# First graph layer of an eight-stage graph and expert network: the row scale applied at the copies instead of to the matrix, first loads and one-hots reordered, more dummy matmuls

### What is the reference?

```python
x1, x2 = inputs @ emb_1, inputs @ emb_2            # inputs = layernorm(x), emb 512x128
sim = softmax(leaky_relu(x1 @ x2.T, 0.2), axis=-1)
vals = edge_vals * sim[edge_row, edge_col]
normalize = segment_sum(vals, edge_row)[:, None]
alpha, beta = exp(alpha_p), exp(beta_p)
denom = beta + normalize * alpha + alpha
for _ in range(5):
    sp = segment_sum(vals[:, None] * out[edge_col], edge_row)
    out = (inputs * beta + (sp + out) * alpha) / denom
x = x + out
```

### Which lines change?

The embeddings (side) are loaded from SyncE's queue instead of ScalarE's. The dummies ahead of the first transposes go from 14 to 17 and BRIDGE["l1g"] from 6 to 9. VectorE normalises x after the first group of dst one-hots, no longer after that of dst and src; ScalarE scales 3 tiles ahead of the copies of the transposed x, 5 behind them, and the last 8 behind both copies of x1 and x2. The matrix is no longer scaled before it is transposed: V = weights * exp + total * I goes to the transpose, ScalarE copies the transpose out, and the row factors k_row and b_row come in at the later copies. Two products with the identity are gone, the beta part of the output is added by VectorE in halves, and the splits of chunk 0 move behind.

```diff
@@ -28,7 +28,7 @@
 SPLIT_SLOTS = 4
 WIDE_SLOTS = 4
 
-BRIDGE = {"l0g": 0, "l0f": 11, "l1g": 6, "l1f": 35, "l2g": 20, "l2f": 23, "l3g": 11, "l3f": 3}
+BRIDGE = {"l0g": 0, "l0f": 11, "l1g": 9, "l1f": 35, "l2g": 20, "l2f": 23, "l3g": 11, "l3f": 3}
 BRIDGE_L3G_OUT = (15, 21)
 HOT_GROUP = 4
 HOTS_AHEAD = 5
@@ -211,7 +211,7 @@
         diag = agg1
         mat_1 = c_ds
         mat_3 = mat_a
-        mat_5T = mat_b
+        n_T = mat_b
         l2g_raw = scratch[0:16, 0:D]
         late_rows = affine[:].rearrange("p c n -> p (c n)")
 
@@ -273,6 +273,7 @@
         @block.sync
         def _(sp):
             sp.dma_start(ends_i[:].rearrange("p n k -> p (n k)"), A["edges"]).then_inc(sm("edges_in"), 16)
+            sp.dma_start(side[:], A["L0_gnn_emb"]).then_inc(sm("emb_in"), 16)
             sp.dma_start(scal[:], A["scalars"].partition_broadcast(P)).then_inc(sm("scal_in"), 16)
 
             def small(dst, src, sem):
@@ -410,7 +411,6 @@
                 act.dma_start(dst, src).then_inc(sm(sem), 16)
 
             small(X[:], A["x"], "x_in")
-            small(side[:], A["L0_gnn_emb"], "emb_in")
 
             def round_chunk(g, it=None):
 
@@ -530,23 +530,25 @@
 
             act.wait_ge(sm("consts"), 1)
             act.activation(warm[:], mhalf[:], ACT.Exp)
-            act.wait_ge(sm("scal_in"), 16)
-            act.activation(ab[:], scal[:, 0:2], ACT.Exp).then_inc(sm("ab"), 1)
             act.wait_ge(sm("edges_in"), 16)
-            weigh_hots(range(4))
+            weigh_hots(range(3))
             plain_x("l0g", "xt")
-            weigh_hots(range(4, 8))
+            weigh_hots(range(3, 8))
             for i, scale in enumerate((-1.0, 1.0)):
                 act.wait_ge(sm("l0g_x12"), i + 1)
                 act.activation(h[:, 0, i * P:(i + 1) * P], pre[i][:, 0:P], ACT.Copy, scale=scale).then_inc(
                     sm("l0g_x12s"), 1)
-                if i == 0:
-                    weigh_hots(range(8, 10))
-            weigh_hots(range(10, EC))
+            weigh_hots(range(8, EC))
+            act.wait_ge(sm("scal_in"), 16)
+            act.activation(ab[:], scal[:, 0:2], ACT.Exp).then_inc(sm("ab"), 1)
             act.wait_ge(sm("min"), 1)
             act.activation(mat_b[:], mat_a[:], ACT.Exp, scale=-1.0, bias=row[:, 0, 0:1],
                            accum_out=row[:, 0, 1:2]).then_inc(sm("exp"), 1)
-            round_chunk(0)
+            act.wait_ge(landed[0], arrived(0))
+            act.activation(w_hi[:, 0, 0:2], raw[:, 0, 0:2], ACT.Copy).then_inc(w_hi_ready, 2)
+            act.wait_ge(sm("l0g_vT"), 1)
+            act.activation(h[:, 1, 0:P], ms[:, 0:P], ACT.Copy).then_inc(sm("l0g_vTs"), 1)
+            act.activation(w_hi[:, 0, 2:4], raw[:, 0, 2:4], ACT.Copy).then_inc(w_hi_ready, 2)
             round_chunk(1)
             act.wait_ge(sm("pre_opened"), 2)
             seed_bias(L0F, 0)
@@ -855,10 +857,9 @@
                     pe.matmul(y[1][:, 0:P], src_hot[:, k], dst_hot[:, k], start=k == 0, stop=k == EC - 1).then_inc(
                         sm("counted"), 1)
 
-            keep_clock(14)
-            weighted_edges(range(1))
+            keep_clock(17)
             turn_x("l0g")
-            weighted_edges(range(1, 3))
+            weighted_edges(range(3))
             pe.wait_ge(sm("xt32"), half_of("xt32", "l0g", 1))
             pe.wait_ge(sm("emb_in"), 16)
             for i in range(2):
@@ -875,27 +876,28 @@
                 pe.matmul(bank_ap[:], opener[0:1, 0:P], opener[0:1, :], start=True, stop=True).then_inc(
                     sm("pre_opened"), 1)
             counted_edges(range(COUNTS_AHEAD))
+            v_T = h[:, 1, 0:P]
+            pe.wait_ge(sm("l0g_v"), 1)
+            pe.transpose(ms[:, 0:P], mat_b[:], ident[:]).then_inc(sm("l0g_vT"), 1)
+            counted_edges(range(COUNTS_AHEAD, COUNTS_AHEAD + 2))
+            pe.wait_ge(sm("l0g_vTs"), 1)
             pe.wait_ge(sm("l0g_a"), 1)
-            pe.transpose(ms[:, 0:P], mat_a[:], ident[:]).then_inc(sm("l0g_aT"), 1)
-            counted_edges(range(COUNTS_AHEAD, COUNTS_AHEAD + 2))
-            pe.wait_ge(sm("l0g_aTs"), 1)
-            pe.matmul(tp[:, 0:P], mat_a[:], mat_b[:], start=True, stop=True).then_inc(sm("l0g_a2"), 1)
+            pe.matmul(tp[:, 0:P], mat_a[:], v_T, start=True, stop=True).then_inc(sm("l0g_zT"), 1)
             pe.wait_ge(sm("l0g_diag"), 1)
-            pe.matmul(wt[1][:, 0:P], mat_b[:], diag[:], start=True, stop=False)
-            pe.matmul(wt[1][:, 0:P], ident[:], diag[:], start=False, stop=False)
+            pe.matmul(wt[1][:, 0:P], v_T, diag[:], start=True, stop=False)
+            pe.matmul(y[0][:, 0:P], diag[:], v_T, start=True, stop=False)
             pe.wait_ge(sm("l0g_m1"), 1)
-            pe.wait_ge(sm("l0g_a2s"), 1)
+            pe.wait_ge(sm("l0g_zTs"), 1)
             pe.matmul(wt[1][:, 0:P], agg2[:], mat_1[:], start=False, stop=True).then_inc(sm("l0g_m3"), 1)
-            pe.matmul(y[0][:, 0:P], diag[:], mat_b[:], start=True, stop=False)
-            pe.matmul(y[0][:, 0:P], ident[:], diag[:], start=False, stop=False)
+            counted_edges(range(COUNTS_AHEAD + 2, COUNTS_AHEAD + 4))
             pe.wait_ge(sm("l0g_m3s"), 1)
-            pe.matmul(y[0][:, 0:P], mat_3[:], agg2[:], start=False, stop=True).then_inc(sm("l0g_m5"), 1)
-            counted_edges(range(COUNTS_AHEAD + 2, COUNTS_AHEAD + 4))
-            pe.wait_ge(sm("l0g_m5s"), 1)
+            pe.matmul(y[0][:, 0:P], mat_3[:], agg2[:], start=False, stop=True).then_inc(sm("l0g_n"), 1)
+            counted_edges(range(COUNTS_AHEAD + 4, COUNTS_AHEAD + 6))
+            pe.wait_ge(sm("l0g_ns"), 1)
             for bank_ap, cols in zip((wt[0], tp), COL_HALVES):
-                pe.matmul(bank_ap[:, 0:D // 2], mat_5T[:], XN[:, cols], start=True, stop=True).then_inc(
+                pe.matmul(bank_ap[:, 0:D // 2], n_T[:], XN[:, cols], start=True, stop=True).then_inc(
                     sm("l0g_out"), 1)
-            counted_edges(range(COUNTS_AHEAD + 4, EC))
+            counted_edges(range(COUNTS_AHEAD + 6, EC))
 
             def graph_matrices(s):
 
@@ -1334,10 +1336,10 @@
 
             dve.memset(bias_hl[:].bitcast(F32), 0.0).then_inc(sm("bias_zero"), 1)
             seat_eps()
+            dve.wait_ge(sm("edges_in"), 16)
+            dve.tensor_copy(ends[:], ends_i[:, 0:2]).then_inc(sm("ends_ready"), 1)
             dve.wait_ge(sm("x_in"), 16)
             statistics("l0g", X[:])
-            dve.wait_ge(sm("edges_in"), 16)
-            dve.tensor_copy(ends[:], ends_i[:, 0:2]).then_inc(sm("ends_ready"), 1)
             dve.wait_ge(sm("ends_ready"), 1)
             dve.wait_ge(sm("consts"), 1)
 
@@ -1350,47 +1352,59 @@
 
             for k in range(0, EC, HOT_GROUP):
                 one_hots(dst_hot, 1, k, "dst_ready")
-                one_hots(src_hot, 0, k, "src_ready")
                 if k == 0:
                     normalise_x("l0g")
+                one_hots(src_hot, 0, k, "src_ready")
             dve.wait_ge(sm("l0g_sim"), 1)
             link(dve.tensor_scalar(mat_b[:], ms[:, 0:P], 0.2, None, ALU.mult))
             link(dve.tensor_tensor(mat_a[:], ms[:, 0:P], mat_b[:], ALU.min))
             dve.tensor_reduce(row[:, 0, 0:1], mat_a[:], AX_X, ALU.min).then_inc(sm("min"), 1)
+            dve.wait_ge(sm("ab"), 1)
+            total, weight_sum = row[:, 0, 1:2], row[:, 0, 4:5]
+            link(dve.tensor_tensor(row[:, 1, 4:5], ab[:, 0:1], ab[:, 1:2], ALU.add))
+            link(dve.tensor_copy(row[:, 1, 0:1], ab[:, 0:1]))
             dve.wait_ge(sm("exp"), nth("exp", "l0g"))
-            link(dve.reciprocal(row[:, 0, 3:4], row[:, 0, 1:2]))
+            link(dve.tensor_tensor(row[:, 1, 1:2], ab[:, 1:2], total, ALU.mult))
+            link(dve.tensor_tensor(row[:, 1, 5:6], row[:, 1, 4:5], total, ALU.mult))
             dve.wait_ge(sm("weighed"), EC)
-
-            link(dve.scalar_tensor_tensor(out=mat_a[:], in0=mat_b[:], scalar=row[:, 0, 3:4], in1=y[0][:, 0:P],
-                                          op0=ALU.mult, op1=ALU.mult, accum_out=row[:, 0, 4:5]))
-
-            dve.wait_ge(sm("ab"), 1)
-            link(dve.tensor_scalar(row[:, 0, 5:6], row[:, 0, 4:5], 1.0, None, ALU.add))
-            link(dve.scalar_tensor_tensor(out=row[:, 0, 6:7], in0=row[:, 0, 5:6], scalar=ab[:, 0:1], in1=ab[:, 1:2],
+            link(dve.scalar_tensor_tensor(out=mat_a[:], in0=mat_b[:], scalar=1.0, in1=y[0][:, 0:P],
+                                          op0=ALU.mult, op1=ALU.mult, accum_out=weight_sum))
+
+            dve.scalar_tensor_tensor(out=mat_b[:], in0=ident[:], scalar=total, in1=mat_a[:],
+                                     op0=ALU.mult, op1=ALU.add).then_inc(sm("l0g_v"), 1)
+
+            link(dve.scalar_tensor_tensor(out=row[:, 0, 5:6], in0=weight_sum, scalar=ab[:, 0:1], in1=row[:, 1, 5:6],
                                           op0=ALU.mult, op1=ALU.add))
-            link(dve.reciprocal(row[:, 0, 7:8], row[:, 0, 6:7]))
-            link(dve.tensor_tensor(row[:, 1, 0:2], ab[:], row[:, 0, 7:8].broadcast_to([P, 2]), ALU.mult))
```

(35 more changed lines are left out.)

### What did one profiled run look like?

The page is one execution under the profiler, slowest core; times in us unless marked ns, Lnnn a source line. Parts: engine busy times, 40 slices in busy tenths (PEclk is TensorE's granted clock), DMA queues, the critical chain, the costliest instruction groups (busy, mean ns, idle before and its releaser), DMA issues.

```text
span 553.8 us, 8444 instructions
## 1 busy us (share of the span) xinstructions
PE 541.4 (98%) x2820; PEld 450.8 (81%) x2820; DVE 498.4 (90%) x483; ACT 425.7 (77%) x442; POOL 98.7 (18%) x69
## 2 busy tenths in 40 slices
PE   7999999999999999999999999999999999999998
PEld 6787888888788897788888888888877778888887
DVE  5799999987788878999999999999988989989996
ACT  5787888884287879788888888888855297887883
POOL 2034331000000003344344344310000000000000
PEclk9999999998999999999999999999999999999999
DMA  7989999896269886889999999999972479899910
GB/s 297 378 279 425 419 419 380 338 334 261 80 229 324 311 318 263 303 320 364 332 359 365 348 357 360 341 352 335 423 288 85 153 269 399 333 369 353 343 58 20
DMA packets 27546, 170.08 MB, mean 307 GB/s; under 512 B 4777, under 2 KB 5162, under 8 KB 7547
## 3 DMA queue, kind: packets, MB, share of 16 engines
q1 hardware_dynamic: 26612, 167.84, 79.9%
q10 hardware_dynamic: 910, 1.93, 1.1%
HBM read 169.49 MB, written 0.26 MB: 307 GB/s over the span
## 4 chain that ended last, share of the span: by engine, by line
PE 87%; DVE 6%; ACT 2%; issue 1%; POOL 0%; DVEq 0%; ACTq 0%; POOLq 0%
PE pre L718 36%; PE y L718 33%; PE tp L746 5%; PE y L738 3%; PE pre L738 2%; DVE w_lo L1204 2%; PE wt L760 1%; ACT w_hi L422 1%; PE wt L1011 1%; PE ms L773 1%; PE ms L738 1%; PE tp L753 1%; DVE st_halves L1149 0%; PE wt L783 0%; DVE XN L1170 0%
## 5 line engine op out<-in xcount | busy, mean ns | idle before, releaser
L1204 DVE TENSOR_TENSOR w_lo<-raw,w_hi 128x2048 fp32r<-128x2048 f32 x144 | 337.8, 2370 | 24.4 <-ACT w_hi L422 23.4
L422 ACT ACTIVATE w_hi<-raw 128x2048 fp32r<-128x2048 f32 x152 | 287.9, 1917 | 0.0
L495 ACT ACTIVATE hT_hi<-tp 128x512 fp32r<-128x512 f32 x66 | 39.5, 599 | 53.9 <-PE tp L746 53.8
L718 PE MATMUL pre<-w_hi,x_hi 128*128 128x512 f32 x288 | 78.1, 393 | 1.1 <-ACT x_hi L435 1.1
L718 PE MATMUL pre<-w_lo,x_hi 128*128 128x512 f32 x288 | 77.5, 391 | 0.0
L718 PE MATMUL pre<-w_hi,x_lo 128*128 128x512 f32 x288 | 77.2, 390 | 0.0
L718 PE MATMUL y<-w_hi,hT_hi 128*128 128x512 f32 x252 | 73.9, 415 | 0.0
L718 PE MATMUL y<-w_lo,hT_hi 128*128 128x512 f32 x252 | 68.1, 392 | 0.0
L718 PE MATMUL y<-w_hi,hT_lo 128*128 128x512 f32 x252 | 67.7, 390 | 0.0
L718 PEld LDWEIGHTS pre<-w_hi,x_hi 128*128 128x128 f32 x288 | 53.3, 188 | 14.2 <-issue 2.7
L718 PEld LDWEIGHTS pre<-w_lo,x_hi 128*128 128x128 f32 x288 | 53.7, 188 | 12.0 <-DVE w_lo L1204 0.7
(11 more groups left out here) (365 smaller groups left out, 526.7 us busy)
## 6 DMA issues: line engine op xcount, KB each, us to landing
raw<-in_chunks SPq DMA_DIRECT2D x156, 1024.0 KB, 5.0
bias_wide<-in_L_ffn_b SPq DMA_DIRECT2D x4, 256.0 KB, 11.6
bias_wide<-in_L_ffn_b ACTq DMA_DIRECT2D x4, 256.0 KB, 6.3
side<-in_L_gnn_emb ACTq DMA_DIRECT2D x1, 512.0 KB, 6.5
affine<-in_L_ffn_W SPq DMA_DIRECT2D x1, 512.0 KB, 6.4
side<-in_L_ffn_W SPq DMA_DIRECT2D x1, 512.0 KB, 11.0
affine<-in_L_gnn_ln_g SPq DMA_DIRECT2D x2, 256.0 KB, 7.1
affine<-in_L_gnn_ln_b SPq DMA_DIRECT2D x2, 256.0 KB, 7.9
```

The source lines that it names most:

```text
L422: act.activation(w_hi[:, g % SPLIT_SLOTS], raw[:, g % RAW_SLOTS], ACT.Copy).then_inc(w_hi_ready, 4)
L495: act.activation(hT_hi[:, (s - 1) % 2], tp[:].rearrange("p (c n) -> p c n", n=P), ACT.Copy).then_inc(hT_hi_ready, 1)
L718: last = pe.matmul(dst, xs[:, k], ws[:, k], start=start and i == 0, stop=stop and i == len(passes) - 1, skip_group_check=seeded)
L1204: dve.tensor_tensor(w_lo[:, i], raw[:, g % RAW_SLOTS], w_hi[:, i].bitcast(F32), ALU.subtract).then_inc(w_lo_ready, 4)
```

### How fast was the old version?

| | before |
|---|---|
| time, median of 3 runs | 555.38 us (553.8 to 555.59) |
| time of the profiled execution | 555.58 us |
| span of the profiled execution | 553.8 us |
| PE busy | 541.4 us (98%), 2820 instructions |
| PEld busy | 450.8 us (81%) |
| DVE busy | 498.4 us (90%) |
| ACT busy | 425.7 us (77%) |
| POOL busy | 98.7 us (18%) |
| HBM read | 169.49 MB, 307 GB/s over the span |
| chain that ended last | PE 87%, DVE 6%, ACT 2% |

### What was predicted before the run?

The kernel was taken as bound by TensorE on the weight pipeline, which starts only when the first graph layer hands over XN. 555.4 - 2.2 (head) - 0.4 (second graph layer's clock) gave near 552.8 us, range 550.8 to 554.9.

### What happened to the run time?

New time over old: 0.9979, so close to no change.

| | before | changed |
|---|---|---|
| median of 20 runs each | 554.05 us (552.65 to 555.81) | 553.07 us (552.59 to 553.70) |
| ratio to before | 1 | 0.9979, 95% interval 0.9970 to 0.9988 |
| profiled execution: time, span | 555.58, 553.8 us | 553.14, 551.3 us |
| PE, DVE, ACT busy | 541.4, 498.4, 425.7 us | 538.9, 499.7, 425.9 us |

The changed kernel is 0.2% faster: 1.2 us by the ratio and by the means of the 20 runs, 1.0 us by the medians. The lowest times of the two are alike, and those above 553.7 us, 16 of the 20 of before, are gone. The two profiled executions differ by 2.5 us in span, more than the medians do: that of before was 1.5 us above the median of its kernel.

A forecast was written before the change was run, and what follows sets the result against it.

The forecast's parts named there:

- First part, up to the masking multiply: Head up to the masking multiply: earlier x and embeddings, embedding products about 1.9 us, multiply from 15.40 to about 13.9, 1.5 us.
- Second part, the new recursion: From masking multiply to output products, 5.36 us before: matrix scaling runs beside the transpose, not ahead; about 0.8 us off.
- The split fits into the wait for rstd, perhaps 0.1 over: In the head: the split moved behind the statistics fits VectorE's 0.68 us wait for rstd, perhaps 0.1 over.
- Head in all: Everything up to XN, at 24.23 us before, through the first and second parts and the moved split: -2.2 us.
- What it loses should move the end one for one: From XN through the first splits into a busy TensorE: time lost in the head moves the kernel's end equally.
- The clock of the second graph layer: After its bridge, clock 0.50 for two microseconds: three more dummies may prevent it, about 1 us, under even odds: -0.4.
- The way to the other side: TensorE's clock drops at a bridge where it held, costing more than the head gains: 556.5 us; chance of slower 0.05.

### Why the prediction came out near, and where its reasons failed

The main cause of the measured gain is TensorE's pace in the first 12 us. In the profiled execution of the kernel before it runs 14 dummies, stands idle for 1.5 us, and does its first real work slowly: the 16 embedding products take 2.68 us. With 17 dummies and x normalised earlier the gap shrinks to 0.5 us or less and they take 1.95 us. This early part alone (the 17 dummies and the new order of loads, one-hots, normalisation and ScalarE's work), with the old recursion and the old bridge, took 552.96 us against 554.46 us for the kernel before in the same batch: the whole gain. Neither half of it does as much. With the 17 dummies alone the old kernel took 554.21 us against 554.73, within noise, its products 2.75 us; with all of the change but 14 dummies the kernel took 554.27 us against 554.73, a smaller gain, and the products 3.48 us. Dummies alone do it in the trace when there are enough to close the gap: with 24 in the otherwise old kernel the products took 2.05 us and all that follows was 1.43 us earlier. The median was 553.48 us against 554.07, an interval that just reaches equality, with no execution above 554.4 us where those of before reach 555.9 us.

What the change removes is therefore a delay in the head that the old kernel has in part of its executions; its lowest time, 552.65 us, is that of the changed kernel, 552.59 us. All three traces of the old kernel's head with 14 or 17 dummies have the delay, so that its lowest times come without it is inferred, not seen. Two sets of times speak for it. All 12 executions of the changed kernel with 14 dummies ran at the full granted clock, and they fall into 552.8 to 553.2 us and 554.3 to 555.0 us. So do the ten at the full clock of the old kernel with a bridge of 9: 552.7 to 553.0 us and 554.3 to 556.0 us.

The sum forecast 552.8 us, and 553.07 us was measured. That it came so near is luck: it subtracted 2.6 us from 555.4 us, but the old kernel's median over 20 runs is 554.05 us and the gain 1.2 us, so a baseline 1.3 us too high offset a gain more than twice too large. The gain of 0.2% lies in the "within 0.3%" that had a chance of 0.27, not in the "faster by over 0.3%" that had 0.68.

**First part, up to the masking multiply: right.** Forecast were embedding products of about 1.9 us because of the closed gap, an exponential at 12.8 us and 1.5 us in all. The trace shows 1.95 us, 12.62 us and 1.81 us, and ScalarE's eight late tiles, 2.44 us, do stand ahead of the exponential. That the delay comes only in part of the executions was not in the sum.

**Second part, the new recursion: this step failed.** Forecast were 0.8 us less between the multiply and the output products, as the scaling no longer stands ahead of the transpose. Measured are 5.36 us before and 5.12 us after, 0.24 us less. V, the matrix that goes to the transpose unscaled, is ready at 14.27 us, but TensorE works its queue in order, and the first six count products, with the two opening products ahead of them, stand before the transpose. The changed kernel on TensorE:

```profile
13.22 0.60 PE L876 MATMUL pre<-opener 1*128 1x512 bf16 x2
13.75 1.60 PE L857 MATMUL y<-raw 128*128 128x128 f32 x12
15.19 0.27 PE L881 MATMUL ms<-ident,mat_b 128*128 128x128 f32 x1
```

In the kernel before the same queue was done just as its transpose became ready (17.30 us, the transpose starts at 17.36), so it cost nothing. That moving the count products would free the rest was not tried.

**"The split fits into the wait for rstd, perhaps 0.1 over": it cost 0.32 us.** VectorE's split holds up GpSimd's power, from which rstd comes. On the changed kernel's GpSimd and VectorE:

```profile
21.71 0.88 POOL L367 TENSOR_TENSOR rstd<-mv,mhalf 128x1 f32<-128x1 f32 x1 [9.07 <-DVE mv L1148]
```

```profile
21.40 0.22 DVE L1148 BATCH_NORM_AGGREGATE mv<-st_halves 128x2 f32<-128x15 f32 x1
21.54 0.63 DVE L1213 TENSOR_TENSOR w_lo<-raw,w_hi 128x512 fp32r<-128x512 f32 x1
22.62 0.73 DVE L1172 TENSOR_SCALAR XN<-X,mv,rstd 128x256 f32<-128x256 f32 x2 [0.46 <-POOL rstd L367]
```

The power took 0.56 us where nothing ran beside it and 0.88 us in all three kernels with a split beside it; with the split moved behind, it took 0.56 us again. The Trainium skill, "SBUF — State Buffer", section "Who interferes with whom", says that a VectorE instruction with two SBUF inputs and a GpSimd instruction that reads SBUF exclude each other, the first to start keeping the port pair to its end. The trace agrees: the split, with the two inputs raw and w_hi, starts 0.17 us before the power, which ends 0.42 us after it.

With 0.12 us for VectorE's update of X in halves, now 0.48 instead of 0.42 us each, this took back more than the recursion had brought: from the multiply to XN it is 8.83 us before and 9.03 us after, where 0.7 us less had been forecast. The new recursion costs time. With the bridge of 6 in both and in the same batch, the kernel with the early part and the old recursion took 552.96 us, that with the new recursion 553.23 us, and at the full granted clock their executions don't overlap (552.34 to 552.99 us against 553.00 to 553.24).

**Head in all: 2.2 us forecast, 1.28 us arrived.** "What it loses should move the end one for one" held in most traces: from XN to the start of the steady pipeline it is 22.26 or 22.27 us in the old kernel, with the 24 dummies (1.43 us earlier at every mark up to there) and in the changed kernel with a bridge of 6 or with 14 dummies; with the early part alone it is 22.35. In the profiled execution of the changed kernel it is 22.60 us, so that of 1.61 us at XN 1.28 are left. There the first two splits of whole chunks took 4.96 us instead of 4.49 and one routing step 0.87 instead of 0.23 us, while GpSimd's broadcasts began at 29.44 us instead of 33.52. The changed kernel with a bridge of 6, the same code up to there, began its broadcasts at 31.64 us and took 4.49 and 0.23 us. So this loss belongs to single executions and goes with early broadcasts; that they are its cause was not tested. In one trace a small load set a limit too: with XN 0.6 us earlier still, the first product waited for it until 24.29 us, later than the 24.10 of the changed kernel.

**The clock of the second graph layer: the term of 0.4 us was about right, but it shows in the mean and not in the median.** The prediction put 1 us on a fall of the granted clock there, at a little under even odds. A granted clock of 0.50 (1.2 GHz of 2.4) stood in three of five traces with 6 dummies, behind 0.49 or 0.50 us in which TensorE was idle; in the two others the same idle time passed without a fall. In the four traces with 9 dummies TensorE was idle for 0.17 us and the clock held. The fall cost 1.1 us, the difference in span of two executions with equal heads. The times of all executions bear it out: the changed kernel with a bridge of 6 had a mean granted clock below 0.999 in five of 12 executions, at 553.95 us in the median against 553.13 for the others; with 9 it had none in 20. The means are 553.59 and 553.08 us, the medians 553.23 and 553.07. In the old kernel, whose times the head's delay scatters as well, 9 dummies alone gave 554.42 us against 554.46 us, with means of 553.99 and 554.44 us. The two costs explain the levels of the profiled executions: slow head and fallen clock 555.58 and 555.76 us, slow head alone 554.55 and 555.01, fallen clock alone 554.00, neither 552.90, 553.14 and 553.24 us.

**The way to the other side** that the prediction named, for 556.5 us, was a clock that falls at another bridge. It did not happen in the changed kernel, but with the split moved behind the normalisation it did: after an idle microsecond the granted clock was 0.83 over 20 to 30 us, and that execution took 554.01 us, the kernel 553.46 us in the median.

### What carries over to other kernels?

Before summing what a change saves, look at how far the executions of the kernel before lie apart: when their scatter is larger than the effect, the profiled one may show a loss that others don't have, and the gain may be that this course becomes rare rather than that every execution gets shorter. Dummies helped here where they reached up to the first real work, or within half a microsecond of it; three more that still left a gap of a microsecond gave nothing that could be measured, ten more gave 1.43 us in the trace. A shorter chain on one engine has to be read against the queue of the next: what stands ahead of the hand-over there keeps the gain. And a median can hide a loss that comes in a minority of executions: with the bridge of 6 in the changed kernel, five of 12 executions lost 0.8 us and the median only 0.2 us.

### What did the runs show of the hardware that was not expected?

The granted clock of the profile's rows doesn't show the slow start. In the changed kernel with 14 dummies instead of 17 it reads 1.00 throughout, while 11 matmul instructions were done from 8 to 10 us and 18 from 12 to 14 us; in the changed kernel 20 from 8 to 10 us (they stand in brackets). The first two lines are of the kernel with 14 dummies, the third is of the changed kernel:

```profile
8.00:10.00 2.00, 2.00 (x11) 1.00 1.00 422
...
12.00:14.00 2.00, 2.00 (x18) 1.00 0.95 388
```

```profile
8.00:10.00 2.00, 2.00 (x20) 1.00 1.03 434
```

The durations tell it. In the kernel before, the weight loads of the 14 dummies took 226 ns in the median, those of all its dummies 140 ns. And where the second graph layer of the kernel before reads a granted clock of 0.50, four 128x128 f32 matmuls in a row (wt<-agg,XN) took 421 ns each and their weight loads 333 ns; the same four in the changed kernel, at 1.00, took 275 and 192 ns. 421 and 333 ns are the medians of the slow embedding products too (14 dummies, new order), and 275 and 192 ns those of the fast ones (24 dummies, old order). So TensorE ran at the lower of its two levels, 1.2 GHz, in the slow heads, though the rows there read 1.00. The Trainium skill, "TensorE: Matmul & The Clock Gate", section "What's actually happening", has half rate as the default state that activity releases, and its section "Seeing it yourself" warns that recorded clock events have been unreliable; both agree with these rows: every trace begins with dummies at the slower pace, whatever clock it records.

GpSimd's first rstd (the power that normalises x for the embeddings) was held up by VectorE as the later one was: 0.95 us in all kernels with the new order, where VectorE's one-hots, also with two SBUF inputs, had started before it, and 0.57 to 0.58 us in the old order, where it started first.
